# Attention in units of four heads, maxima two units ahead, and the queries' split on GpSimd

**Profiler page.** How to read it: one execution, slowest core, us unless ns; L and a number is a source line. 1 busy time by engine, 2 the same in 40 slices (tenths; PEclk the granted TensorE clock), 3 DMA queues, 4 the chain that set the end, 5 groups by cost and what they waited for, 6 DMA issues and landing times.

```text
span 785.8 us, 9216 instructions
## 1 busy us (share of the span) xinstructions
PE 694.2 (88%) x3228; PEld 402.5 (51%) x3229; DVE 356.9 (45%) x976; ACT 271.3 (35%) x371; POOL 47.8 (6%) x52
## 2 busy tenths in 40 slices
PE   4999999999976679996958779999999998978997
PEld 2666666666654469995723323323323344443454
DVE  4415312030166713322735466867768735425134
ACT  1111111111123214342253235656656655723410
POOL 0000000000100025554000000000000000000000
PEclk9999999999999979999868668989989989969999
DMA  9985006030011341222395000434451100050102
GB/s 306 364 288 175 0 1 229 0 113 1 1 59 48 113 122 57 76 64 71 111 144 84 2 1 1 68 57 69 75 82 37 29 2 1 1 153 8 54 28 80
DMA packets 48127, 62.40 MB, mean 79 GB/s; under 512 B 8068, under 2 KB 41253, under 8 KB 47669
## 3 DMA queue, kind: packets, MB, share of 16 engines
q1 hardware_dynamic: 45972, 56.09, 27.6%
q0 software_dynamic: 2112, 5.77, 2.6%
HBM read 44.15 MB, written 11.09 MB: 70 GB/s over the span
## 4 chain that ended last, share of the span: by engine, by line
PE 73%; DVE 16%; issue 3%; ACT 3%; DMA 3%; POOL 0%; DVEq 0%; POOLq 0%; ACTq 0%; SPq 0%
PE ps L758 12%; PE ps L769 12%; PE ps L1206 7%; PE ps L1115 7%; DVE arena L1864 6%; PE ps L1187 5%; PE ps L916 4%; PE ps L924 4%; PE ps L1255 4%; PE ps L1244 3%; PE ps L942 3%; PE ps L731 3%; PE ps L973 2%; PE ps L842 2%; PE ps L1267 2%
## 5 line engine op out<-in xcount | busy, mean ns | idle before, releaser
L1864 DVE TENSOR_REDUCE arena<-ps 128x1 f32<-128x416 f32 x256 | 140.9, 586 | 71.4 <-PE ps L1115 68.8
L1423 ACT ACTIVATE arena<-ps 104x1024 f32<-104x1024 f32 x128 | 124.7, 1020 | 84.4 <-PE ps L1187 84.3
L1115 PE MATMUL ps<-arena 97*128 97x416 bf16 x256 | 89.4, 383 | 17.8 <-DVE arena L1864 6.0
L758 PE MATMUL ps<-xnT,arena 128*128 128x512 f32 x208 | 102.0, 616 | 0.9 <-DVE xnT L1493 0.9
L769 PE MATMUL ps<-arena 128*128 128x256 f32 x416 | 98.8, 382 | 0.0
L769 PEld LDWEIGHTS ps<-arena 128*128 128x128 f32 x416 | 80.0, 192 | 33.4 <-issue 25.0
L1294 ACT ACTIVATE arena<-ps 128x512 f32<-128x512 f32 x52 | 31.0, 597 | 175.0 <-PE ps L758 175.0
L1187 PE MATMUL ps<-arena 100*104 100x512 bf16 x256 | 81.9, 409 | 2.3 <-ACT arena L1423 2.2
L1115 PEld LDWEIGHTS ps<-arena 97*128 97x128 bf16 x256 | 23.4, 101 | 114.0 <-DVE arena L1864 90.0
L1206 PE MATMUL ps<-arena 104*32 104x512 f32 x512 | 74.8, 659 | 0.0
L1493 DVE COPY xnT<-ps 128x512 f32<-128x512 f32 x32 | 21.0, 686 | 112.6 <-PE ps L731 112.6
(11 more groups left out here) (203 smaller groups left out, 675.6 us busy)
## 6 DMA issues: line engine op xcount, KB each, us to landing
arena<-in_W SPq DMA_DIRECT2D x16, 512.0 KB, 9.7
arena<-in_ctxT SPq DMA_DIRECT2D x4, 1664.0 KB, 8.6
arena<-in_ctxN SPq DMA_DIRECT2D x4, 1664.0 KB, 12.9
arena<-arena SPq DMA_DIRECT2D x48, 128.0 KB
arena<-in_pW SPq DMA_DIRECT2D x8, 512.0 KB, 4.6
last_k_parts<-arena SPq DMA_DIRECT2D x24, 104.0 KB, 1.8
arena<-last_k_parts SPq DMA_DIRECT2D x8, 312.0 KB
x_tok<-in_x SPq DMA_DIRECT2D x4, 512.0 KB, 9.3
```

The costliest lines, as they stand in the source:

```text
L758: ins = pe.matmul(ps[:, 4 + k % 2, :], ctxT_s[:, b % 2, c, f * P:f * P + P], xnT[:, c, S * b:S * b + S], start=(c == 0), stop=(c == KC - 1))
L1115: pe.matmul(ps[:, place % 2, 0:KF], Q2[0:KR + 1, i, h, j * P:j * P + P], K2[0:KR + 1, i, h, :], start=True, stop=True).then_inc(s_sc, 1)
L1423: act.activation(pexp2[0:KT, u % 4, :, :], ps[0:KT, 2 + 2 * (u % 2):4 + 2 * (u % 2), :], ACT.Exp).then_inc(f_pe, 1)
L1864: dve.tensor_reduce(cmax2[:, h, j:j + 1], ps[:, place % 2, 0:KF], AX.X, ALU.max).then_inc(f_scu, 1)
```

**Timings so far.**

| what | value |
|---|---|
| times of three runs | 783.14, 785.92, 791.22 us |
| the profiled execution | 787.58 us, span 785.8 us |
| TensorE matmuls busy | 694.2 us, 88% |
| VectorE busy | 356.9 us, 45% |
| ScalarE busy | 271.3 us, 35% |
| GpSimd busy | 47.8 us, 6% |
| maxima's reduces (L1864) | 256, 140.9 us busy |
| maxima's products (L1115) | 256, 89.4 us busy |
| score products (L1187) | 256, 81.9 us busy |
| values products (L1206) | 512, 74.8 us busy |
| exponentials (L1423) | 128, 124.7 us busy |

**Computes.**

```python
x = x + _L0_xattn_ref(_layernorm(x), ctx_1024, ctx_1024)          # L0 stage, gelu(x @ ctx.T) @ ctx
x = x + _L0_ffn_ref(_layernorm(x), Wg, W1, W2)                    # 8 experts, capacity T // 8 by top_k
x = x + _L1_xattn_ref(ctx_1024, _layernorm(x), mask, Wq, Wk, Wv, Wo, rel_bias)
x = x + _L1_ffn_ref(_layernorm(x), Wp1, bp1, Wp2, bp2, W1, b1, W2, b2, Wo, bo)

# _L1_xattn_ref, 4 batches, 512 queries, 1601 keys, 16 heads of 16
scores = einsum('bqhd,bkhd->bhqk', q, k) + rel_bias[:, bucket(k_pos - q_pos)]
attn = softmax(where(mask, scores, -1e9))
out = einsum('bhqk,bkhd->bqhd', attn, v).reshape(B, T_q, 256) @ Wo.T

# _L1_ffn_ref, one expert for each batch
last = hidden[:, -1, :]
sel = argmax(softmax(gelu(last @ Wp1 + bp1) @ Wp2 + bp2))
h = gelu(hidden @ W1[sel] + b1[sel])
return hidden + 0.3 * ((h @ W2[sel] + b2[sel]) @ Wo + bo)

# _L0_ffn_ref: the threshold of each expert is its 256th largest probability
_, top_idx = top_k(probs.T, T // E)
```

**Modification.** The maxima are made by unit (four heads of one batch, 16 maxima), two units ahead of the scores, so that 32 of 256 come ahead of the steps and the rest in the first 56 of the 64 steps. Each unit's maxima are split and turned by themselves. Small pieces (turning maxima, values, columns, projecting half a batch, the choice of the expert) stand at fixed steps on bank 7, in place of whole chains in the last 16 steps. The queries of batches 1 to 3 are taken once by ScalarE in f32 and split in three by GpSimd; batch 0's still are by TensorE and ScalarE. Norms of the last part are made by GpSimd, roots in shares of VectorE within steps. The last part's first hidden products stand ahead of batch 3's turn. KF falls from 416 to 400 columns. The threshold search of the first router works on turned probabilities, with the count summed by VectorE.

```diff
-KF = 416
+KF = 400
...
+MU = HG * TB
+UNITS = B * NG
+STEPS = UNITS * CT
+AHEAD = 2
...
+GROUPS = ((0, 2), (2, 3), (3, 4))
+ROUTE_STEP, LOGIT_STEP = 59, 60
+def slot(st):
+    u, t = divmod(st, CT)
+    if t == 1:
+        return ("max rows", u + 1) if u + 1 < UNITS else None
+    if t == 2:
+        return ("values", u - 1) if u >= 1 else None
+    if st == ROUTE_STEP:
+        return ("route", 0)
+    if st == LOGIT_STEP:
+        return ("logits", 0)
+    for b in range(B - 1):
+        x = st - (b + 1) * NG * CT
+        if x in (3, 4):
+            return ("turn", b, x - 3)
+        if x in (7, 8):
+            return ("project", b, x - 7)
+        if x in (15, 16):
+            return ("turn4", b, x - 15)
+    return None
+LAST_TURNS = [(("turn4", B - 1, 0), 6), (("turn4", B - 1, 1), 7), (("route", 2), 6), (("logits", 2), 7)]
+FAST = Pieces(
+    [(("queries", b, k), 6 + k) for b in range(2) for k in range(KC)]
+    + [(("queries", 2, 0), 6), (("queries", 2, 1), 7), (("max rows", 0), 6), (("queries", 3, 0), 7), (("queries", 3, 1), 6)]
+    + [(slot(st), 7) for st in range(STEPS + 1) if slot(st) is not None]
+    + [(("values", UNITS - 1), 7), (("turn", B - 1, 0), 6), (("turn", B - 1, 1), 7), (("route", 1), 6), (("logits", 1), 7)] + LAST_TURNS)
...
```

TensorE: threshold search of the first router:

```diff
+            pe.wait_ge(s_soft, 2)
+            pe.transpose(ps[:, 1, 0:P], pr.rearrange("p t e -> p (t e)"), eye).then_inc(s_prT, 1)
             for r in range(ROUNDS):
                 pe.wait_ge(s_ge, r + 1)
-                for t in range(NT):
-                    ins = pe.matmul(ps[:, 0, 0:CAND * E], ones_b[:, :], ge_b[:, :, t, :], start=(t == 0), stop=(t == NT - 1))
-                ins.then_inc(s_cnt, 1)
+                pe.matmul(ps[:, 0, 0:CAND], same_e[:, :], counts[:, :], start=True, stop=True).then_inc(s_cnt, 1)
                 last_keys(3 + r)
+            pe.wait_ge(s_soft, 3)
+            pe.transpose(ps[:, 0, 0:P], kept[:, CAND:CAND + 1].broadcast_to([P, P]), eye).then_inc(s_prT, 1)
 
...
```

TensorE: fast way:

```diff
+                def max_product(m):
+                    w, n = divmod(m, MU)
+                    b, g = divmod(w, NG)
+                    i = b % 2
+                    if n == 0 and g == 0 and b < 2:
                         pe.wait_ge(f_ones[b], 16 * 2)
+                    if n == 0 and g % 2 == 0:
+                        pe.wait_ge(f_rows[i][g // 2], 16 * ROW_LOADS * (b // 2 + 1))
+                    if m >= 2:
+                        pe.wait_ge(f_scu, m - 1)
                     h, j = divmod(n, TB)
+                    pe.matmul(ps[:, m % 2, 0:KF], Q2[0:KR + 1, i, g * HG + h, j * P:j * P + P], K2[0:KR + 1, i, g * HG + h, :],
                               start=True, stop=True).then_inc(s_sc, 1)
 
+                def max_products(lo, hi):
+                    for m in range(lo, min(hi, UNITS * MU)):
+                        max_product(m)
+                def turn_maxima(w):
+                    x = ("max rows", w)
+                    pe.wait_ge(s_nm, w + 1)
+                    mt = bank_free(FAST, x)[:, 0:256].bitcast(BF16)
                     for j in range(TB):
+                        ins = pe.transpose(mt[0:VW, j * P:j * P + P], nmb2[:, j, :, :].rearrange("p t h -> p (t h)"), eye_b[:, :])
+                    ins.then_inc(s_made, 1)
 
...
+                for k in range(KC):
+                    turn_queries(0, k)
                 queries(0)
+                query_rest(0)
+                query_rest(1)
+                for k in range(KC):
+                    turn_queries(1, k)
+                max_products(0, 2)
+                queries(1, lambda i: max_products(2 + 2 * i, 4 + 2 * i))
+                for k in range(KC):
+                    turn_queries(2, k)
+                    max_products(10 + 2 * k, 12 + 2 * k)
+                queries(2, lambda i: max_products(14 + 2 * i, 16 + 2 * i))
+                turn_maxima(0)
+                for k in range(KC):
+                    turn_queries(3, k)
+                    max_products(22 + 2 * k, 24 + 2 * k)
+                queries(3, lambda i: max_products(26 + 2 * i, min(28 + 2 * i, AHEAD * MU)))
+                pe.wait_ge(s_qf, KC * (B - 1))
+                for st in range(STEPS + 1):
+                    u, t = divmod(st, CT)
+                    b, g = divmod(u, NG)
+                    first = (u + AHEAD) * MU + t * HG
+                    if st < STEPS:
+                        if t == 0:
+                            pe.wait_ge(f_mr[u % 2], 48 * (u // 2 + 1))
                         for hp in range(HG // 2):
+                            c = 2 * st + hp
+                            if c >= 2:
+                                pe.wait_ge(f_pe, c - 1)
                             for j in range(2):
                                 h = g * HG + hp * 2 + j
+                                ins = pe.matmul(ps[0:KT, 2 + 2 * (c % 2) + j, :], K2[0:KROWS, b % 2, h, t * KT:t * KT + KT], Q2[0:KROWS, b % 2, h, :],
                                                 start=True, stop=True)
                             ins.then_inc(s_st, 1)
+                            max_products(first + hp, first + hp + 1)
+                    make(slot(st))
                     if st >= 1:
+                        i, tv = divmod(st - 1, CT)
+                        bv = i // NG
+                        c = 2 * (st - 1)
                         if tv == 0 and i % NG == 0 and bv >= 2:
                             pe.wait_ge(f_v[bv % 2], 16)
+                        pe.wait_ge(f_pe, c + 2)
                         if tv == 0 and i >= 1:
                             pe.wait_ge(f_oc, i)
+                        if tv == 0 and i == 0:
+                            taken(FAST, ("queries", 3, 1))
                         for j in range(HG):
                             ins = pe.matmul(ps[VW * j:VW * j + VW, 6, :], V2[0:KT, bv % 2, tv, i % NG * HG + j, :],
+                                            pexp2[0:KT, (c + j // 2) % 4, j % 2, :],
                                             start=(tv == 0), stop=(tv == CT - 1), tile_position=(0, VW * j))
                         ins.then_inc(f_pv, 1)
+                    if st < STEPS:
+                        max_products(first + 2, first + HG)
...
+                pe.wait_ge(f_scu, UNITS * MU)
+                part4_hidden(0, 0, 2)
+                turn_values(UNITS - 1)
+                part4_hidden(0, 2, FC)
+                pe.wait_ge(s_acc_f, B)
+                pe.wait_ge(f_oc, UNITS)
+                for k in range(KC):
+                    turn_piece(FAST, ("turn", B - 1, k))
+                pe.wait_ge(f_pe, 2 * STEPS)
+                reasoned(0, 0)
+                for k in range(KC):
+                    taken(FAST, ("turn", B - 1, k))
+                project(B - 1, 4)
+                for k in range(KC):
+                    taken(FAST, ("turn4", B - 2, k))
+                route(FAST, 1)
+                reasoned(0, 1)
+                route_logits(FAST, 1)
+                last_part(FAST)
 
...
+            def last_part(pieces):
+                part4_hidden(1, 0, FC)
+                for m in range(KC):
+                    reasoned(1, m)
+                pe.wait_ge(s_ln, 4 * B)
+                for k in range(KC):
+                    turn_piece(pieces, ("turn4", B - 1, k))
+                pe.wait_ge(s_res, 2 * B)
+                out(0)
+                for k in range(KC):
+                    taken(pieces, ("turn4", B - 1, k))
+                route(pieces, 2)
+                part4_hidden(2, 0, 2)
+                route_logits(pieces, 2)
+                part4_hidden(2, 2, FC)
+                taken(pieces, ("logits", 2))
+                out(1)
+                for m in range(KC):
+                    reasoned(2, m)
+                part4_hidden(3, 0, FC)
+                out(2)
+                for m in range(KC):
+                    reasoned(3, m)
+                out(3)
...
```

ScalarE:

```diff
+            def take_queries(b):
+                for m in range(KC):
+                    use = KC * (b - 1) + m
+                    act.wait_ge(s_q, KC * b + m + 1)
+                    if use >= 4:
+                        act.wait_ge(s_qs, use - 3)
+                    act.activation(qf_of[use % 4], ps[:, 2 + 2 * (b % 2) + m, :], ACT.Copy, scale=a128[:, b:b + 1]).then_inc(s_qf, 1)
...
```

VectorE: threshold search:

```diff
-            with dve.Fori(0, ROUNDS // 2) as two:
-                for j in range(2):
-                    r = two * 2 + j
-                    c3 = Chain(s_dvr, r * STEPS)
-                    c3.step(dve, dve.tensor_tensor(cand[:, :, :], cur.unsqueeze(1).broadcast_to([P, CAND, E]),
-                                                   cand_c[:, bass.ds(r * CAND, CAND)].unsqueeze(2).broadcast_to([P, CAND, E]), ALU.bitwise_or))
-                    dve.tensor_tensor(ge_b[:, :, :, :],
-                                      pr.unsqueeze(1).broadcast_to([P, CAND, NT, E]),
-                                      cand.bitcast(F32).unsqueeze(2).broadcast_to([P, CAND, NT, E]), ALU.is_ge).then_inc(s_ge, 1)
```

(156 more changed lines are left out.)

680 lines of the change are left out of this document (309 added, 371 removed).

**After the run.** The kernel now needs 5.2% less time.

The changed kernel takes 744.5 us (median; 741.9 to 747.0) against 784.5 before: a ratio of 0.948, 95% interval 0.941 to 0.955. The forecast was 717 us with a range of 698 to 742. The direction was right, and 27.5 us of the forecast gain were missing. The profiled execution has a span of 745.1 us.

The account below looks back on a forecast made before the run. The prediction took the chain of waits through prologue, steps and tail, plus the router search, as what the change acts on: 786 - 41 - 13 - 10 - 3 = 719 us. It predicted 717 us, range 698 to 742.

Parts of the forecast that it names:

- forecast -41: Prologue, first query products to first values product: only 32 maxima before the steps and GpSimd splitting later queries save about 41 us.
- forecast -13: The 64 attention steps: 219 us instead of about 228, minus 9 to perhaps minus 15, taken as minus 13.
- absolute sum: The steps: 56 at a pitch of 3.2 us, 8 at 2.3 us, plus 21, giving 219 us.
- the 228 that were taken: The steps: length assumed for the kernel before the change, about 228 us.
- raised its 9 to 13 for vanishing stalls: The steps: minus 9, perhaps minus 15 since the last sixteen steps lose their stalls; minus 13 taken.
- 8 x 2.3: The steps: eight of the 64 counted at 2.3 us each, beside 56 at 3.2 us.
- scenario of a slower kernel: VectorE, GpSimd and one-bank pieces couple engines every step; 4.5 us per step, 288 us, about 792 us in all; slower: 0.03.
- forecast -10: Tail after the steps: hidden products fill the waits of the last turn and projection, minus 10 us.
- of 90 us about 78 is products: Tail: about 78 of its 90 us was taken to be products, in support of minus 10 us.
- forecast -3: Router search: rounds shortened from 3.25 to 2.8 us, less 1.5 us for two turns, minus 3 us.
- 2.8 us for a round of the search: Router search: a round falls from 3.25 us, with seven small instructions for the comparison and one counting matmul for sixteen.
- the forecast's sum of 719 us: Whole kernel: 786 us less 41, 13, 10 and 3 gives 719 us.

**Why the prediction was right in direction and its gain 27.5 us too large.**

**What the gain is.** The main cause of the faster kernel is the prologue, the stretch from the first query product to the first values product: 82.4 us before, 43.5 us after, 38.9 of the 40.7 us that the span lost. Undoing parts one by one splits it. With 64 maxima ahead of the steps again instead of 32, this stretch took 61.9 us, so halving them is worth 18.4 us there (and 11.9 us in the time of the whole kernel, by the medians: with 64 ahead the steps and the tail were 5.7 and 6.1 us shorter). With the queries split by TensorE and ScalarE again it took 44.25, so moving the split to GpSimd is worth 0.7, which is within the spread of the same stretch in four traces (41.2 to 43.7). With both undone it took 63.3, and with the old order of the pieces on top 77.4: the order is worth 14.1 us. The last 5 us up to 82.4 were not taken apart; what still differs there is, among other things, how the maxima are turned (in halves of 32, through the maxima's own banks).

**The prologue (forecast -41, measured -38.9): right in size, partly by luck.** The forecast named two reasons and did not add them up to 41. The first was that only 32 maxima stay ahead of the steps; it priced 32 at 18 us, about half of them hidden by query work, and putting 32 back behind that work cost 18.4. The second was that TensorE and ScalarE no longer pass remainders to and fro, because GpSimd splits. In the new order of the pieces this passing costs 0.7 us (1.4 with 64 maxima ahead): the remainder products stand beside the next batch's turn, and ScalarE takes turned columns between two parts. What the forecast did not name, this order, was worth 14.1 us. So the passing did cost time in the old order, and its place was enough to end that; whether GpSimd's split would have ended it in the old order too was not run. GpSimd's split also held up ten small VectorE operations in this stretch, 4.8 us in place of 1.8.

**The steps (forecast -13, measured -7.5).** The forecast's absolute sum was 219 us and the trace shows 215.9. The kernel before had 223.4 us there and not the 228 that were taken, and the forecast had raised its 9 to 13 for vanishing stalls. The last eight steps, without maxima, took 24.3 us and not 8 x 2.3 = 18. The step that failed is a term that the forecast's sum put at nothing, what GpSimd's work does to VectorE (it named that work only in its scenario of a slower kernel). A new stall came from it: GpSimd's sums into the residual rows hold up small VectorE operations. An operation on 16 columns took 2.24 us instead of 0.17 beside a GpSimd sum of 2.35 us, and the next 1.87 instead of 0.19, in one step that became 4 us longer (7.5 us instead of 3.4). With these sums put behind the last norm the steps took 210.0 us, 13.4 less than before. How the rest of the steps' gain divides among the 400 columns, the small pieces at fixed steps and the norms on GpSimd was not taken apart.

On this the Trainium skill, page SBUF — State Buffer, section Who interferes with whom, says that a VectorE instruction in a two-port mode and a GpSimd instruction lock each other out of a shared pair of ports for the whole instruction, that a VectorE instruction with two SBUF inputs contends with a GpSimd instruction that reads SBUF, and that a reduce on this chip never contends. The trace agrees: the 16-column scaling and subtraction waited for the length of the GpSimd sum, while the reduces of the maxima kept their usual 0.5 us each beside GpSimd's operations.

**The tail (forecast -10, measured +1.7): the largest miss.** The forecast had the last part's hidden products fill the waits of the last turn and projection. The step that failed was "of 90 us about 78 is products", which left 12 us of waits to fill. TensorE was busy for 80.97 of the 91.07 us before, it stood still for only about 5.4 us between products, and the last 4.7 us of the span have none in either kernel. In the changed kernel it is busy for 79.25 of 92.77. What was filled came back as one new wait: the first hidden products stand directly behind the last step, and the weights they need are asked for only when the choice of the experts is done. TensorE waited 5.57 us for them and then ran eight products in 5.46 us instead of 3.7. With weights that wait for no choice (batches 0 and 1 always get those of experts 0 and 1) the tail took 85.3 us. With the GpSimd sums moved away it also took 85.3 us, because the choice no longer has two operations of 2.2 and 1.85 us in it; the whole kernel took 733.6 us. Of the 11.7 us that the tail missed, 7.5 are this wait, made longer by the same contention. Without it the tail is 5.8 us shorter than before, about the 5.4 us for which TensorE had stood still there, so the 10 were out of reach.

**Ahead of the attention (forecast -3, measured +3.9).** The forecast took 2.8 us for a round of the search; it is 3.03 us, since each comparison with a count is two instructions, and seven of them take 1.97 us in place of one comparison of 1.09; the two turns eat most of what the ten rounds save (the first alone starts the search 1.8 us later, at 228.27 instead of 226.51 us), and the tokens' first load comes only 0.3 us earlier. On the two instructions the Trainium skill, page VectorE: DVE Perf Modes, section Two Vector instructions with no wait between them, says that an operation that also writes out its accumulator is two instructions, the main one and an accumulator read; the trace agrees, with 70 compare and 70 read records for 70 comparisons. The other 4 us were a surprise: the expert blocks, whose code did not change, became slower. With the old search in the changed kernel they stayed slow and the time was 744.2 us, so they do not come from the search. Their cause is open.

The sum of the misses: 6.9 us ahead of the attention, 2.1 in the prologue, 5.5 in the steps and 11.7 in the tail make 26.2, which is the way from the forecast's sum of 719 us to the profiled span of 745.1; the forecast itself was rounded down to 717, and the median of the changed kernel is 744.5.

**What to carry to other kernels.**

When work moves to GpSimd, look at which VectorE operations run at the same time and what hangs on them: a tiny one can wait for the whole GpSimd instruction, and if a choice, a load or a bank hangs on it, the wait travels (here 11 us by the medians, for sums that nobody needed until the end). When pieces of two engines alternate, try another order as well as moving the work to a third engine. And before writing down a gain for filling waits in a tail, add up the idle time of the engine there; then ask which load the earlier work will wait for.

**What was not expected of the hardware.**

- A VectorE operation on 2 rows and 8 columns took 2.20 us beside a GpSimd sum of 2.36 us, and 0.22 us without it.
- TensorE's granted clock was 0.70 of full speed over the prologue of before and 0.88 over that of the changed kernel, a mean over time at its two levels, 1.2 and 2.4 GHz. Time at the lower one was part of what waiting cost: a pair of query products took 1.02 us at the full clock and up to 2.07 at the lower one.
- The expert blocks took 7.6 us each before and 8.3 in the changed kernel (means of the first seven intervals), with the same instructions and a granted clock of 1.00 in both (from 301 to about 340 us); all seven variants showed the slower pace too. Between the second-layer products of two blocks in the chain of waits of before there are 7.5 to 7.6 us:

```profile
301.72 3.46 PE ps L924 x16
...
309.19 3.46 PE ps L924 x16
...
316.83 3.46 PE ps L924 x16
```

and in the changed kernel 7.7 to 8.3:

```profile
310.28 3.46 PE ps L993 x16
...
318.52 3.46 PE ps L993 x16
...
326.81 3.46 PE ps L993 x16
...
334.50 3.70 PE ps L993 x16
```

In four of five blocks between 301 and 342 us of the changed kernel, TensorE's weight loads for the first layer start after 0.48 to 0.91 us of idle time in which nothing in the profile is waited for ("issue"); before, they have no such gap. One block of each, first before and then changed:

```profile
304.80 3.76 PEld L916 LDWEIGHTS ps<-arena 128*128 128x128 f32 x32
```

```profile
305.67 3.65 PEld L985 LDWEIGHTS ps<-arena 128*128 128x128 f32 x32 [0.91 <-issue]
```

What makes this gap is open.
